# Last two iterations of a pipelined graph-attention block: W2's halves and LN2's turns in the banks of scores and turned probabilities, W2's pieces in two blocks of 16

**Trace summary.** One profiled execution on the slowest core, in us unless ns is written; L12 is line 12 of the kernel. 1 busy time (PEld: TensorE's weight loads), 2 busy tenths in 40 slices (PEclk: granted clock), 3 DMA queues, 4 the chain that ended last, 5 costly groups with the idle time before them and its releaser, 6 DMA issues.

```text
span 909.6 us, 19371 instructions
## 1 busy us (share of the span) xinstructions
PE 853.7 (94%) x6332; PEld 731.8 (80%) x6332; DVE 667.6 (73%) x2203; ACT 588.7 (65%) x1577; POOL 516.7 (57%) x784
## 2 busy tenths in 40 slices
PE   5677699999999999999999999999999999999988
PEld 5656588888888888888888888888888888889877
DVE  3467878696887869687786968778696877868643
ACT  2466766686766667676666866666686766668611
POOL 2456566574656657465665746565574656557532
PEclk9689999999999999999999999999999999999999
DMA  6917381635427162543716354371725437072100
GB/s 202 192 35 171 79 193 48 149 68 139 122 75 184 51 157 67 134 120 82 180 48 162 74 131 111 90 173 48 172 66 125 114 93 170 25 168 53 36 24 24
DMA packets 78211, 99.07 MB, mean 109 GB/s; under 512 B 18208, under 2 KB 45088, under 8 KB 78112
## 3 DMA queue, kind: packets, MB, share of 16 engines
q1 hardware_dynamic: 76240, 94.93, 42.7%
q10 hardware_dynamic: 1872, 2.90, 1.2%
HBM read 22.29 MB, written 8.39 MB: 34 GB/s over the span
## 4 chain that ended last, share of the span: by engine, by line
PE 63%; DVE 21%; issue 5%; POOL 4%; ACT 3%; DMA 2%; SPq 2%; ACTq 0%; DVEq 0%
PE dense L332 28%; PE dense L398 15%; PE pt_bank L364 8%; DVE probs L693 6%; PE pv_bank L381 5%; PE score_bank L349 4%; DVE norm L762 3%; DVE stats L746 2%; DVE hid_lo L777 2%; DVE x_mid L743 2%; POOL probs L903 2%; PE dense L409 2%; SPq L240 2%; DVE hid_hi L774 2%; POOL rstd L868 1%
## 5 line engine op out<-in xcount | busy, mean ns | idle before, releaser
L903 POOL TENSOR_SCALAR probs<-probs,row_inv 128x256 f32<-128x256 f32 x512 | 247.4, 496 | 227.4 <-DVE row_inv L699 223.9
L555 ACT ACTIVATE probs<-probs,neg_max 128x256 f32<-128x256 f32 x512 | 256.2, 504 | 56.8 <-DVE neg_max L693 56.3
L693 DVE CUSTOM_DVE_ANT_0 probs<-score_bank,mask_add 128x256 f32<-128x256 f32 x512 | 194.6, 416 | 50.3 <-PE score_bank L349 49.9
L950 POOL TENSOR_TENSOR hid_lo<-hidden,hid_hi 128x512 fp32r<-128x512 f32 x80 | 107.3, 1348 | 108.1 <-DVE hid_hi L774 108.1
L364 PE MATMUL pt_bank<-ident,probs 128*128 128x128 f32 x1024 | 158.0, 277 | 7.8 <-POOL probs L903 7.6
L398 PE MATMUL dense<-w_hi,hid_hi 128*128 128x256 f32 x512 | 153.5, 300 | 3.6 <-DVE x_mid L743 2.8
L565 ACT COPY probs_t<-pt_bank 128x512 f32<-128x512 f32 x160 | 93.7, 586 | 81.5 <-PE pt_bank L364 81.3
L398 PE MATMUL dense<-w_hi,hid_lo 128*128 128x256 f32 x512 | 143.6, 280 | 0.0
L398 PE MATMUL dense<-w_lo,hid_hi 128*128 128x256 f32 x512 | 143.4, 280 | 0.0
L364 PEld LDWEIGHTS pt_bank<-ident,probs 128*128 128x128 f32 x1024 | 118.4, 141 | 29.3 <-POOL probs L903 11.2
L774 DVE CAST hid_hi<-hidden 128x512 fp32r<-128x512 f32 x128 | 85.1, 675 | 72.9 <-ACT hidden L610 72.4
(11 more groups left out here) (95 smaller groups left out, 1688.7 us busy)
## 6 DMA issues: line engine op xcount, KB each, us to landing
stack<-proj SPq DMA_DIRECT2D x504, 128.0 KB, 2.5
norm<-in_x SPq DMA_DIRECT2D x16, 512.0 KB, 4.1
x_mid<-in_x SPq DMA_DIRECT2D x32, 256.0 KB, 2.8
out<-x_mid SPq DMA_DIRECT2D x32, 256.0 KB, 2.5
adj_u<-in_adj SPq DMA_DIRECT2D x16, 128.0 KB, 2.6
probs_t<-in_w ACTq DMA_DIRECT2D x1, 1024.0 KB, 12.3
stack<-proj ACTq DMA_DIRECT2D x8, 128.0 KB, 4.7
x_mid<-in_w SPq DMA_DIRECT2D x1, 512.0 KB, 11.8
```

The costliest lines, as they stand in the source:

```text
L555: nc.scalar.activation(probs[:, t % 4, q, :], probs[:, t % 4, q, :], ACT.Exp, bias=neg_max[:, t, q:q + 1], scale=-1.0, accum_out=row_sum[: ...
L693: nc.vector.tensor_tensor_reduce(probs[:, t % 4, q, :], score_bank[t % 2][:, S * q:S * q + S], mask_add[:, QT * b + q, :], -SCALE, HUGE, A ...
L903: last = nc.gpsimd.tensor_scalar(probs[:, t % 4, q, :], probs[:, t % 4, q, :], row_inv[:, t, q:q + 1], 1.0, ALU.mult, ALU.mult)
L950: nc.gpsimd.tensor_tensor(hid_lo[:, f, :], hidden[:, f % HIDDEN_RING, :], hid_hi[:, f, :].bitcast(F32), ALU.subtract).then_inc(hid_lo_by_p ...
```

**Timings so far.**

| what | value |
|---|---|
| median of 3 runs | 912.12 us (911.6 to 913.35) |
| the profiled execution's own time | 911.44 us |
| its span in the profile | 909.6 us |
| TensorE matmul (PE) busy | 853.7 us (94%) |
| TensorE weight load (PEld) busy | 731.8 us (80%) |
| VectorE (DVE) busy | 667.6 us (73%) |
| ScalarE (ACT) busy | 588.7 us (65%) |
| GpSimd (POOL) busy | 516.7 us (57%) |

**Task.**

```python
nx = _layernorm(x, ln1_g, ln1_b)
q = (nx @ Wq + bq).reshape(B, S, HEADS, HEAD_DIM)     # k and v alike
scores = jnp.einsum('bqhd,bkhd->bhqk', q, k) / np.sqrt(HEAD_DIM)
scores = jnp.where(adj_mask[:, None, :, :], scores, NEG)
attn = jax.nn.softmax(scores, axis=-1)
out = jnp.einsum('bhqk,bkhd->bqhd', attn, v).reshape(B, S, H)
x = x + out @ Wo + bo
nx = _layernorm(x, ln2_g, ln2_b)
mlp = jax.nn.gelu(nx @ W1 + b1, approximate=False) @ W2 + b2
return x + mlp
```

**Change tried.** For j > G, that is in iterations 17 and 18, W2_0 goes to the first score bank, LN2's two turns go to the second score bank and the first bank of turned probabilities, and W2_1 to the second bank of turned probabilities. In those iterations all 16 pieces of W2_0 stand at step 2, ahead of LN2's turns (steps 5 and 6), and all 16 of W2_1 at step 8, behind them. Semaphores for filled and for read banks are made for seven banks. Everywhere else the calls only get j as an argument, so that they find the bank; the lines left out are of that kind.

```diff
@@ -27,12 +27,16 @@
 }
 DENSE_BANKS = 3
 
+CLOSING = {"W2_0": 3, "LN2T0": 4, "LN2T1": 5, "W2_1": 6}
+
 
 
 STEPS = 16
 COPIED_BY_DVE = (3, 4, 6, 8, 11, 13)
 
 MLP_PIECES = (0, 0, 0, 0, 4, 3, 3, 3, 3, 5, 0, 0, 5, 6, 0, 0)
+
+CLOSING_PIECES = (0, 0, 16, 0, 0, 0, 0, 0, 16, 0, 0, 0, 0, 0, 0, 0)
 HIDDEN_RING = 3
 HID_LO_BY_DVE = (1, 4, 7)
 
@@ -49,15 +53,16 @@
     def units(self, j):
         return [n for n, (_, back) in DENSE.items() if self.has(j, back)]
 
-    def bank(self, name):
-        return DENSE[name][0]
+    def bank(self, j, name):
+        return CLOSING[name] if j > self.groups and name in CLOSING else DENSE[name][0]
 
     def uses(self, j, name, back=0):
 
-        bank = self.bank(name)
-        before = sum(self.bank(n) == bank for i in range(j - back) for n in self.units(i))
-        units = self.units(j - back)
-        return before + sum(self.bank(n) == bank for n in units[: units.index(name) + 1])
+        i = j - back
+        bank = self.bank(i, name)
+        before = sum(self.bank(k, n) == bank for k in range(i) for n in self.units(k))
+        units = self.units(i)
+        return before + sum(self.bank(i, n) == bank for n in units[: units.index(name) + 1])
 
 
...
-        dense = [psum(f"dense{i}") for i in range(DENSE_BANKS)]
+        dense = [psum(f"dense{i}") for i in range(DENSE_BANKS)] + score_bank + pt_bank
...
-        filled = [sem(f"filled{i}") for i in range(DENSE_BANKS)]
-        read = [sem(f"read{i}") for i in range(DENSE_BANKS)]
+        filled = [sem(f"filled{i}") for i in range(len(dense))]
+        read = [sem(f"read{i}") for i in range(len(dense))]
...
         def wait_filled(engine, j, unit, back=0):
-            wait(engine, filled[plan.bank(unit)], plan.uses(j, unit, back))
+            wait(engine, filled[plan.bank(j - back, unit)], plan.uses(j, unit, back))
 
         def wait_free(engine, j, unit):
-            wait(engine, read[plan.bank(unit)], plan.uses(j, unit) - 1)
+            wait(engine, read[plan.bank(j, unit)], plan.uses(j, unit) - 1)
 
         def wait_read(engine, j, unit, back=0):
-            wait(engine, read[plan.bank(unit)], plan.uses(j, unit, back))
-
-        def bank_of(unit):
-            return dense[plan.bank(unit)]
-
-        def chunks_of(unit):
-            return bank_of(unit)[:].rearrange("p (k s) -> p k s", k=KC)
+            wait(engine, read[plan.bank(j - back, unit)], plan.uses(j, unit, back))
+
+        def bank_of(j, unit):
+            return dense[plan.bank(j, unit)]
+
+        def chunks_of(j, unit):
+            return bank_of(j, unit)[:].rearrange("p (k s) -> p k s", k=KC)
 
         def load_weight(engine, name, w):
             engine.dma_start(raw[name], w.rearrange("(c p) n -> p c n", p=P)).then_inc(w_in[name], 16)
...
                     wait(pe, hid_hi_ready, FC * (j - 3) + piece + 1)
                     wait_hid_lo(pe, j - 3, piece)
                 for i, (a, b) in enumerate(((0, 0), (0, 1), (1, 0))):
-                    last = pe.matmul(bank_of(unit)[:, H * u:H * u + H], hid[a][:, piece, P * tile:P * tile + P],
+                    last = pe.matmul(bank_of(j, unit)[:, H * u:H * u + H], hid[a][:, piece, P * tile:P * tile + P],
                                      split["w2"][b][:, piece, :], start=(piece == 0 and u == 0 and i == 0),
                                      stop=(piece == FC - 1 and i == 2), skip_group_check=True)
                 if piece == FC - 1 and u == QT - 1:
-                    last.then_inc(filled[plan.bank(unit)], 1)
+                    last.then_inc(filled[plan.bank(j, unit)], 1)
...
                 for t in range(QT * b, QT * b + QT):
                     wait(pe, norm2_ready, TILES * (j - 2) + t + 1)
                     for k in range(KC):
-                        last = pe.transpose(bank_of(unit)[:, S * k + P * (t % QT):S * k + P * (t % QT) + P],
+                        last = pe.transpose(bank_of(j, unit)[:, S * k + P * (t % QT):S * k + P * (t % QT) + P],
                                             norm2[:, t, P * k:P * k + P], ident[:])
-                last.then_inc(filled[plan.bank(unit)], 1)
+                last.then_inc(filled[plan.bank(j, unit)], 1)
...
 
-            def dense_second(j, t, pieces):
-
+            def dense_second(j, t):
+
+                pieces = MLP_PIECES if plan.has(j, 1) else CLOSING_PIECES
                 if plan.has(j, 3):
-                    for n in range(pieces, pieces + MLP_PIECES[t]):
+                    for n in range(sum(pieces[:t]), sum(pieces[:t + 1])):
                         mlp_out(j, n)
                 if plan.has(j, 0) and t in (14, 15):
                     project(j, t - 12)
@@ -496,7 +502,7 @@
                     dense_first(j, t)
                     if attends and t >= 2:
                         turn(j, t - 2)
-                    dense_second(j, t, sum(MLP_PIECES[:t]))
+                    dense_second(j, t)
                     if attends and t in (6, 10, 14):
                         values(j, (t - 6) // 4)
                 if j == 0:
...
```

More of the change, by code:

```diff
@@ L408, in turn_norm1 @@
                 for t in range(TILES):
-                    last = pe.transpose(bank_of(unit)[:, P * t:P * t + P], norm1[:, t, P * k:P * k + P], ident[:])
-                last.then_inc(filled[plan.bank(unit)], 1)
+                    last = pe.transpose(bank_of(j, unit)[:, P * t:P * t + P], norm1[:, t, P * k:P * k + P], ident[:])
+                last.then_inc(filled[plan.bank(j, unit)], 1)
             def turn_norm2(j, b):
@@ L429, in project @@
                 wait_free(pe, j, unit)
-                three(bank_of(unit)[:], lambda a, k: w[a][:, k, P * c:P * c + P], lambda b, k: ln1[b][:, k, :],
-                      filled[plan.bank(unit)])
+                three(bank_of(j, unit)[:], lambda a, k: w[a][:, k, P * c:P * c + P], lambda b, k: ln1[b][:, k, :],
+                      filled[plan.bank(j, unit)])
             def project_v(j, b):
@@ L439, in project_v @@
                     tile = QT * b + t
-                    three(bank_of(unit)[:, H * t:H * t + H], lambda a, k: ln1[a][:, k, P * tile:P * tile + P],
-                          lambda c, k: split["wv"][c][:, k, :], filled[plan.bank(unit)] if t == QT - 1 else None)
+                    three(bank_of(j, unit)[:, H * t:H * t + H], lambda a, k: ln1[a][:, k, P * tile:P * tile + P],
+                          lambda c, k: split["wv"][c][:, k, :], filled[plan.bank(j, unit)] if t == QT - 1 else None)
             def project_out(j, b):
@@ L451, in project_out @@
                     tile = QT * b + t
-                    three(bank_of(unit)[:, H * t:H * t + H], lambda a, k: att[a][:, k, P * tile:P * tile + P],
-                          lambda c, k: split["wo"][c][:, k, :], filled[plan.bank(unit)] if t == QT - 1 else None)
+                    three(bank_of(j, unit)[:, H * t:H * t + H], lambda a, k: att[a][:, k, P * tile:P * tile + P],
+                          lambda c, k: split["wo"][c][:, k, :], filled[plan.bank(j, unit)] if t == QT - 1 else None)
             def mlp_in(j, f):
@@ L462, in mlp_in @@
                 wait_free(pe, j, unit)
-                three(bank_of(unit)[:], lambda a, k: w[a][:, k, P * f:P * f + P], lambda b, k: ln2[b][:, k, :],
-                      filled[plan.bank(unit)])
+                three(bank_of(j, unit)[:], lambda a, k: w[a][:, k, P * f:P * f + P], lambda b, k: ln2[b][:, k, :],
+                      filled[plan.bank(j, unit)])
             def dense_first(j, t):
@@ L578, in split_norm1 @@
                     wait_filled(act, j, "V1")
-                nc.scalar.copy(norm1_hi[:, k, :], bank_of(f"LN1T{k}")[:]).then_inc(norm1_hi_ready, 1)
+                nc.scalar.copy(norm1_hi[:, k, :], bank_of(j, f"LN1T{k}")[:]).then_inc(norm1_hi_ready, 1)
             def split_norm2(j, b):
@@ L584, in split_norm2 @@
                     wait_filled(act, j, "W1_7", back=1)
-                nc.scalar.copy(norm2_hi[:, :, S * b:S * b + S], chunks_of(f"LN2T{b}")).then_inc(norm2_hi_ready, 1)
+                nc.scalar.copy(norm2_hi[:, :, S * b:S * b + S], chunks_of(j, f"LN2T{b}")).then_inc(norm2_hi_ready, 1)
             def split_proj(j, m):
@@ L592, in split_proj @@
                     wait(act, stacked[m + 1], 16 * STACK_DMAS * j)
-                nc.scalar.activation(proj[:, m // 2, 2 * (m % 2), :], bank_of(unit)[:], ACT.Identity,
+                nc.scalar.activation(proj[:, m // 2, 2 * (m % 2), :], bank_of(j, unit)[:], ACT.Identity,
                                      bias=qk_bias[:, 2 * (m % 2) + m // 2:2 * (m % 2) + m // 2 + 1],
@@ L601, in copy_v @@
                 nc.scalar.copy(v_nat[:, b].rearrange("p t h -> p (t h)"),
-                               bank_of(unit)[:]).then_inc(read[plan.bank(unit)], 1)
+                               bank_of(j, unit)[:]).then_inc(read[plan.bank(j, unit)], 1)
             def gelu(j, f):
@@ L609, in gelu @@
                     wait_hid_lo(act, j - 2, f - HIDDEN_RING)
```

(18 more changed lines are left out.)

**Estimate beforehand.** The prediction took TensorE to bound the last 47 us whenever it isn't waiting. W1 4.1 us earlier and the last W2 another 0.75 us made 4.85 us (0.53%) off 912.12 us: 907.3 us, range 906.0 to 908.9.

**After the run.** The kernel now needs 0.74% less time.

The changed kernel takes 906.05 us (median of 4 runs, 905.45 to 906.07), the kernel before 912.74 us on the same chip (median of 4, 911.6 to 913.72). The ratio is 0.9926, with a 95% interval of 0.9912 to 0.994: faster by 0.74%. Put on the 912.12 us from which the forecast started, that is 905.4 us.

What follows compares the result with a forecast made beforehand.

Steps and rivals of the forecast that it cites:

- 4.1 because W1 starts earlier: In the last 47 us, W1 was to start near 878.4 us and not at 882.46: 4.1 us earlier.
- 0.75 because the last W2 no longer waits: At the end, the last W2 was to start straight behind W1's unchanged 48 matmuls: another 0.75 us.
- the normalised rows keep the last turn (LN2's second transposition) near 872.0 us: After Wo, the DVE and GpSimd chain stays, so the last turn can't start before about 871.9 us.
- 16 pieces of W2 fit ahead of it: Behind Wo1's last matmul at 865.27 us, 16 pieces take 5.8 us and end near 871.2, before the last turn.
- 16 are left behind it in place of 25: Behind the last turn, ending near 872.7 us, only 16 pieces were to remain, not 25, taking 5.7 us.
- TensorE without pauses would draw a lower clock: In the tail, the last 32 pieces run at half speed, 11.5 us more, ending near 919 us; slower: 0.02.

**Why the prediction came out as it did.**

**The step that failed.** The forecast took the closing stretch (from the gelu of W1_7 for the group before the last to the last matmul) of one profiled execution of the kernel before and subtracted 4.85 us: 4.1 because W1 starts earlier and 0.75 because the last W2 no longer waits. Two things were missing from that sum. It kept the durations of W1 and of the last W2, which are 0.53 us shorter without stops. And it put at nothing what the kernel before loses in other executions than the profiled one, where the clock falls behind its longest stop: 1.03 us in one of three profiles. With the first corrected the sum is 5.38 us and gives 906.7; the other 1.3 us down to the measured 905.4 lie in what executions of the kernel before lose beyond the profiled one, and how much of that is this fall stays open.

**The main cause of the gain.** In its last 45 us this kernel is bound by TensorE wherever it isn't waiting, and the change removed the waits without changing the work: PE is busy for 853.7 us before and 853.6 after. Before, it waited four times there, 5.0 us in all (2.8 for VectorE to read Wo1's bank, 0.5 for normalised rows, 0.9 for W2_1 to be read, 0.8 for W1_7's gelu); after, once for 0.3 us. The closing stretch took 43.50 us before and 38.16 after, and the part ahead of that moved by 0.05 us.

**Right: which wait is filled by what.** The forecast said that the normalised rows keep the last turn (LN2's second transposition) near 872.0 us, that 16 pieces of W2 fit ahead of it, that 16 are left behind it in place of 25, and that W1 starts near 878.4 us. The trace shows 871.91, 48 matmuls for 75, and 878.37. Neither half of the change does it alone: with the new banks but the old places of the pieces the closing stretch took 42.04 us (1.46 less than before), with the blocks but the old banks 45.60 (2.10 more, of which 1.65 went when the stop was filled with idle matmuls), with both 38.16 (5.34 less). New banks alone leave TensorE without work it may do, since only four pieces stand ahead of LN2's turn; blocks alone still queue behind Wo1's bank, and then behind that of LN2's first turn.

**Undersized: a stop costs more than its wait.** The sum kept W1 at 11.46 us and the last W2 at 11.55, as the chain of before has them, and took 4.85 us in all. Both durations held the restart behind a stop. Without stops they are 11.21 and 11.27 us, 0.53 us less, and 4.85 and 0.53 make 5.38, against the 5.34 that the traces show. With W2_1 alone put back in its old bank the 0.9 us wait came back and W1 took 11.45 us again. The timeline of the kernel before shows how (start us, us, engine, line, operation, operands, and the idle time ahead with what ended it):

```profile
868.35 0.39 PE L398 MATMUL dense<-w_hi,hid_hi 128*128 128x256 f32 x1 [2.80 <-DVE x_mid L743]
868.57 0.28 PE L398 MATMUL dense<-w_lo,hid_hi 128*128 128x256 f32 x1
868.69 0.28 PE L398 MATMUL dense<-w_hi,hid_lo 128*128 128x256 f32 x1
```

Behind a stop the second matmul starts 0.22 us after the first; in a row they start every 0.117. And a matmul is recorded with 0.28 us (its end is modelled), so in a row 0.16 us of it overlap the next, and a stop exposes them: together about 0.27 us. The page "TensorE: Matmul & The Clock Gate" of the Trainium skill, "Step-by-step: what each phase is for", says that the drain of one matmul overlaps the fill of the next, so that back to back only the streaming counts; the trace agrees, with 0.25 us for the stop ahead of W1 and 0.28 for the one ahead of the last W2.

**Not in the sum: the clock behind the stop.** The forecast priced the kernel before from one profiled execution, in which the granted clock stayed at 1.00 through the closing stretch. That wasn't every execution. In another of the same kernel the clock fell to 0.50 (1.2 of 2.4 GHz) about 1.3 us after TensorE had started again behind its 2.8 us stop, and stayed there until about 874.4 us; the stretch took 44.53 us and not 43.50. With the blocks but the old banks W2_0's 48 matmuls took 7.47 us in place of 5.7. Filling the stop speaks for it as the cause: with 22 matmuls that nobody needs put into it, the clock stayed at 1.00, those 48 matmuls took 5.90 us and the stretch 43.95 us and not 45.60. These are single profiles, and the fall isn't in every execution, but the mean granted clocks agree: with the stop filled in the kernel before, 3 of 12 executions had 0.985 or lower, and without it 18 of 23. In the closing stretch the fall stood behind three of the five profiled stops of 2.7 to 2.8 us, and in none of the five profiles without such a stop. The forecast had it the wrong way round: it feared that TensorE without pauses would draw a lower clock, and it is the pause that is followed by one. Without the stop, the clock stayed at 1.00 through the closing stretch in both profiles of the changed kernel. The same page of the Trainium skill, "Part 1: The HAM clock gate", says that the gate passes pulses by how busy the engine has lately been; the sign of the effect here agrees with it.

**What remains open.** The medians differ by 6.5 to 6.7 us (ratio 0.9926 twice, intervals 0.9911 to 0.9942), the traces with full clock by 5.3. On the first median of 912.12 us the ratio makes 905.4 us, below the forecast range of 906.0 to 908.9. The excess of about 1.2 us has the size of one fall (1.03 us in the kernel before). Filling the stop in the kernel before moved its median by 0.8 us, from 912.72 to 911.9, but with a ratio of 0.9992 and an interval of 0.9979 to 1.0005. The mean clocks say where the excess goes: the executions of the kernel before with more than 0.985 (14 of the 71 run with the experiments) have a median of 911.4 us, and those of the changed kernel (8 of 9) 906.05, which is 5.35 us apart, as in the traces; the other 57 of the kernel before have 912.9. So the excess goes with the executions of a lower mean clock. The mean doesn't tell where the clock fell, so how many have the fall in the closing stretch stays open. A second source of spread lies ahead of the change: in three profiles, one of the kernel before and two of kernels with the blocks but the old banks, the clock was also down shortly after 100 us, and the closing stretch began at 864.1 to 864.5 us where the other seven profiles have 862.1 to 863.2. In a profile of the changed kernel it was down from about 94.5 to 98 us, and the stretch began at 863.2. Whether the kernel before has more of these than the changed one isn't known.

**What to carry to other kernels.**

In the last iterations of a software pipeline, look at which buffers no stage uses any more, and give them to whoever waits for a free one; then move work that depends on nothing new into the wait for what does. Do both: here the new banks alone gave a quarter to a third of the gain (1.46 of 5.34 us in the profiles, 0.25 of 0.74% in the medians), and the new order alone none (ratio 1.0009, 0.9996 to 1.0022). When a stop of the bounding engine is removed, take its restart out of the durations of what follows as well, and look at more than one execution of the kernel before, since the one that was profiled may be one in which the stop cost least.

**What the runs showed of the hardware.**

- A stop of TensorE of 2.7 to 2.8 us in a busy stretch was followed, 0.8 to 1.3 us after it started again, by a granted clock of 0.50 for some 3.4 us: in the one profile each of the two kernels with half of the change and in one of three of the kernel before. In the other two, with the same stop, it stayed at 1.00. With the stop filled to 0.2 us by idle matmuls it stayed at 1.00 in both kernels tried, one profile each.
- At a granted clock of 0.50 the 128x256 matmuls started every 0.21 us, and every 0.117 us at 1.00.
- Without a stop, 48 matmuls of 128x512 took 11.21 us, and 11.45 to 11.46 behind one. 96 of 128x256 took 11.27 us in the changed kernel's profiles without a stop, and 11.55 behind one. In two profiles all 96 started 0.119 us apart and not 0.117, at a granted clock of 1.00, which nothing here explains.
